# A two-layer graph convolution with a routed feed-forward: where the second product, three rows of w2 and the fills of the lists are placed

## The chip, the cores and the metric

The kernel runs on one core of a Trainium2 chip. The metric is the device time of one execution in microseconds, taken as the median of several runs. Before the change it was 2990.11 us (three runs, 2989.14 to 2997.02). The engines are called TensorE (PE, with its weight loads as PEld), VectorE (DVE), ScalarE (ACT), GpSimd (POOL) and SyncE (SP).

## What is computed

6250 nodes with 256 features, 206,250 directed edges with self-loops (100,000 drawn pairs in both directions, sorted by destination), 8 experts of hidden width 682. Everything is float32 outside.

```python
def conv(z, W, b):                       # norm = dis[src] * dis[dst], dis = 1/sqrt(degree)
    h = z @ W
    msg = h[src] * norm[:, None]
    return jax.ops.segment_sum(msg, dst, num_segments=n) + b
z = jax.nn.relu(conv(_layernorm(x), W1, b1))
z = conv(z, W2, b2)
x = x + z / jnp.maximum(jnp.linalg.norm(z, axis=-1, keepdims=True), 1e-12)
# routed feed-forward on t = _layernorm(x): top 2 of 8 experts, gates normed to 1
h = jax.nn.silu(t @ w1[e].T) * (t @ w3[e].T)
x = x + sum(gate[e] * (h @ w2[e].T))     # over the two chosen experts
```

## The kernel before

The nodes stand in 49 blocks of 128 rows (a 50th is padding). The edges become a matrix of 49 x 49 cells of 128 x 128 counts, so that a layer's sum over edges is a product of the cells with the rows. Rows enter that product as two float16 halves (`parts`: a high part, and the low part that is left), scaled so that they fit. The program of each engine is written out by hand; engines are tied by semaphores alone, and each runs its own list in order. The stages are these.

1. *Start.* Edges are taken apart, degrees counted with one-hot products, x is normalised and multiplied with W1 (`turn`, `times_w`, L893 to L918). The degrees' roots go through DRAM to change their layout (L494 to L497).
2. *Halves.* The largest row sets the scale (`top_row`, L1448 to L1472). Then ScalarE makes all 50 high halves in one loop (L751 to L755) and VectorE the low halves (L1473 to L1478). The prefixes of block 1 (`prefix`, evicted by `keep_prefix`) stand behind these on ScalarE.
3. *The rounds of layer 1* (`rounds`, L994). A round handles one block d of destinations, in seven batches q of seven cells. TensorE builds a batch one ahead (`build`, L972), sums the slots of the next block at q = 1 to 3 (`to_slots`, L960), aggregates (`aggregate`, L989, 14 matmuls) and takes prefixes for the block after that (L932 to L950). ScalarE copies each built batch to float16 (`take_cells`, L764) and evicts the prefixes (L732). VectorE makes the one-hot tiles in the order of `block_hots` (L1517): `cell_hots` for the builds (L1491), `slot_hots` for the slot sums (L1432), window operations between (L1379 to L1424), and `take_sums` (L1502), which adds the self-loops to a finished block. `cell_hots(d + 1, .., 0, 0)` writes the buffer that the builds of batches 4 and 5 read, so it waits for the sixth build. SyncE stores every batch of cells to DRAM (L515). The loop body holds two blocks.
4. *The product of layer 2.* The same loop as in stage 1 runs for the second layer over all 50 blocks: VectorE scales (L1331), TensorE transposes (L896) and multiplies with W2 (L904), ScalarE applies the bias and relu between (L674) and squares (L684), VectorE scales the product (L1336). Then the largest row is found again and the halves are made again (L754, L1477) into the same `parts`.
5. *Layer 2.* `aggregate` again, its cells fetched from DRAM (`fetch_cells`, L527) one block ahead as buffers come free. VectorE finishes each block in place in `acc` (sums with self-loops L1687, bias L1691, norm, residual L1701, layernorm), TensorE routes it, and after each group of blocks (`SIZES`) VectorE chooses experts and places rows (`choose`, `place`), and POOL scatters them into the experts' lists in DRAM (L634). SyncE also brings x again (L539), and pieces of w3 and w2 (`some_weights`).
6. *The lists' ends.* When the last group is placed, POOL writes eight tiles of dummy rows behind the eight lists (L637 to L639), and VectorE works out the schedule of tiles (up to L1830). SyncE loads w1 and most of w3 (L583 to L585) once layer 2's matmuls are over, waits for all scatters, and then loads the first three of six rows of w2 (L590, 591), whose place in `late` has held the buffers of the graph.
7. *Experts.* 106 tiles of 128 rows; SyncE loads a tile (L602), TensorE multiplies in float32 with w1 and w3 (L1143) and w2 (L1160), POOL adds the rows to the output.

There is a branch (`if_left`) for edges that found no slot; it is not taken here, but its code is jumped over.

Of the kernel before, what the change touches and what calls it, by code (L numbers as in the profile page):

```python
# [39 lines left out]
P = 128  # L40
N = 6250
# [57 lines left out]
W13_DMAS, W2_DMAS = 27, 27  # L99
# [3 lines left out]
UN, XU = 5, 6  # L103


def build(nc, x, src, dst, dst_spans, W1, b1, W2, b2, router, w1, w3, w2, out):
    with ExitStack() as ctx:
# [13 lines left out]
        dis_dram = dram("dis_rows", (NBLK, P))  # L121
# [4 lines left out]
        acc = sb("acc", [P, NBLK, D])  # L126

# [20 lines left out]
        assert behind_small + 2 * D + HELD * ROW <= W2_KEPT * NE * D  # L148
# [45 lines left out]
        parts = cflat[:, 0:PARTS * NBLK * D // 2].bitcast(F16).rearrange("p (q b d) -> p q b d", q=PARTS, b=NBLK)  # L194

# [12 lines left out]
        pair_numbers = fixed_buf(P, BF16).rearrange("p (n t) -> p n t", t=2)  # L208
        code = fixed_buf(TILES)
# [22 lines left out]
        dis_hl = count_buf(LO)  # L232
        dis_bt = count_buf(P)
# [16 lines left out]
        dis_unscaled = sb("dis_unscaled", [P, NBLK])  # L250
        idx_ring = sb("idx_ring", [P, SLOTS, JT], I32)
# [10 lines left out]
        near = tiles2[:, 0:near_cols].bitcast(BF16).rearrange("p (c g s t) -> p c g s t", c=CHUNKS, g=CHUNK // 2 + 1, t=2)  # L262
        dis = sb("dis", [P, NBLK])
# [29 lines left out]

        gr_i = hid[:, 0:GQ * GT * P].bitcast(I32)
# [16 lines left out]
        w2s = late.rearrange("p (c n) -> p c n", c=NHC)  # L311
        ps = ctx.enter_context(nc.psum_tensor("ps", [P, 8, 512], F32))
# [7 lines left out]
        psDis = ps[:, 6, 0:NBLK]  # L320
# [6 lines left out]
        psScale = ps[:, 6, 0:1]  # L327
        psSum = [ps[:, 6 + r, 0:D] for r in range(2)]

# [6 lines left out]
        spans_loaded = sem("spans_loaded")  # L336
# [9 lines left out]
        bounds_made = sem("bounds_made")  # L346
        bounds_stored = sem("bounds_stored")
        bounds_loaded = sem("bounds_loaded")
        dis_made = sem("dis_made")
        dis_stored = sem("dis_stored")  # L350
        dis_back = sem("dis_back")
# [37 lines left out]
        left_step = sem("left_step")  # L389
        left_asked = sem("left_asked")  # L390
# [30 lines left out]
        loops_done = sem("loops_done")  # L421
# [22 lines left out]
        out_stored = sem("out_stored")  # L444
# [15 lines left out]

        def acc_block(b):
            return acc[:, bass.ds(b, 1), :].rearrange("p a d -> p (a d)")

# [17 lines left out]
        def _(sp):  # L481
# [11 lines left out]

            sp.wait_ge(dis_made, 1)  # L494
            sp.dma_start(dis_dram.rearrange("b (c n) -> (b c) n", n=LO), dis_hl[0:HI, :]).then_inc(dis_stored, 16)
            sp.wait_ge(dis_stored, 16)
            sp.dma_start(dis_bt[0:NBLK, :], dis_dram).then_inc(dis_back, 16)  # L497
# [5 lines left out]
            def store_u(layer):  # L503

                with sp.Fori(0, NBLK // 2, 1) as i:
                    for r in range(2):
                        sp.wait_ge(parts_made, 2 * i + (NBLK * layer + r + 1))
                        sp.dma_start(dram_block(U[layer], NBLK, i, r).rearrange("p (q d) -> p q d", q=PARTS),
                                     parts[:, :, bass.ds(2 * i + r, 1), :].rearrange("p q a d -> p (q a) d")).then_inc(u_stored[r], 16)

            with sp.Fori(0, NB, 1) as d:
                for q in range(BATCHES):

                    sp.wait_ge(cells_ready, BATCHES * d + (q + 3))
                    sp.dma_start(kept_rows(BATCHES * d + q), cells[q].rearrange("p t n -> p (t n)")).then_inc(cells_stored[q], 16)  # L515
            with if_left(sp, left_regs):
                sp.dma_start(gr_i[0:GP, :], dst_spans).then_inc(spans_loaded, 16)
                sp.wait_ge(bounds_made, 1)
# [4 lines left out]
            with if_left(sp, left_regs):  # L523
                store_u(1)
# [1408 lines left out]
```

## Time and profile before

| | before |
|---|---|
| median of the runs | 2990.11 us |
| the profiled execution | 2996.9 us, of which the span 2994.8 |
| TensorE busy (weight loads) | 2673.9 us, 89% (2163.4, 72%) |
| VectorE, ScalarE, GpSimd busy | 1679.4, 959.7, 270.0 us |
| chain that ended last | TensorE 66%, VectorE 12%, issue 10% |
| mean granted clock of TensorE | 0.961 of full speed |
| moved by DMA | 238.37 MB, 80 GB/s over the span |

Rows of a timeline give the start and the length in us, the engine, the line, the operation with its tiles, how many instructions were merged, and in brackets the idle time ahead of it with what ended that. A row of a group gives the instructions and, behind the bar, their busy time in us, the mean length of one in ns, and the engine's idle time ahead of them. A row of stretches gives the window, its length, and each engine's busy time in it, then the granted clock, the share of the DMA engines, and GB/s.

### The profile page before, as it was taken

How to read it: one execution, taken by the hardware profiler on the slowest of the kernel's cores; microseconds unless marked ns; L12 is line 12 of the kernel's file. 1: busy time of each engine (PE TensorE's matmuls, PEld its weight loads, DVE VectorE, ACT ScalarE, POOL GpSimd, SP SyncE). 2: the span in 40 equal slices, each digit the busy share in tenths (PEclk: the TensorE clock that was granted, in tenths of full speed). 3: DMA queues.
4: the chain of work that ended last, by engine and by line, in shares of the span. 5: the costliest groups of instructions: out<-in, count | busy, mean ns of one | idle time of the engine just before them, and what ended most of it. 6: DMA issues, size and time to landing. Idle time of an engine off the chain costs nothing.

```text
span 2994.8 us, 68822 instructions
## 1 busy us (share of the span) xinstructions
PE 2673.9 (89%) x21976; PEld 2163.4 (72%) x21977; DVE 1679.4 (56%) x3568; ACT 959.7 (32%) x1868; POOL 270.0 (9%) x218
## 2 busy tenths in 40 slices
PE   3873999999999999998599999994799999999998
PEld 2862777777777777776498888883577777777776
DVE  9986787787887877875523333334233333333333
ACT  1544444444444444446411111111122222222221
POOL 0000000000000000000001022214011121111112
PEclk9995999999999999999799999996899999999999
DMA  3000211111111111111166576666222122212221
GB/s 117 0 1 10 75 74 70 74 74 70 74 71 73 74 70 74 74 74 47 47 178 187 170 216 196 184 183 228 57 32 32 31 32 34 32 31 32 33 32 25
DMA packets 163866, 238.37 MB, mean 80 GB/s; under 512 B 19867, under 2 KB 159420, under 8 KB 163056
## 3 DMA queue, kind: packets, MB, share of 16 engines
q1 hardware_dynamic: 136026, 203.50, 21.3%
q0 software_dynamic: 20736, 27.32, 5.3%
q10 hardware_dynamic: 7020, 6.40, 0.6%
q8 instruction: 56, 0.92, 0.1%
q14 instruction: 28, 0.23, 0.0%
HBM read 124.74 MB, written 113.06 MB: 79 GB/s over the span
## 4 chain that ended last, share of the span: by engine, by line
PE 66%; DVE 12%; issue 10%; DVEq 2%; DMA 1%; ACT 1%; POOL 1%; ACTq 0%; SPq 0%; POOLq 0%
PE ps L989 24%; PE ps L1143 16%; PE ps L1160 9%; PE ps L960 3%; PE ps L972 3%; PE ps L1152 2%; DVE late L1491 2%; PE ps L950 2%; DVE late L1403 2%; DVE hid L1397 2%; DVE late L1414 2%; DVE late L1432 2%; PE ps L944 1%; PE ps L932 1%; PE ps L904 1%
## 5 line engine op out<-in xcount | busy, mean ns | idle before, releaser
L989 PE MATMUL ps<-w 128*128 128x256 f16 x9604 | 1136.8, 275 | 39.6 <-DVE tick L1655 32.0
L989 PEld LDWEIGHTS ps<-w 128*128 128x128 f16 x9604 | 930.9, 99 | 157.3 <-issue 38.4
L1143 PE MATMUL ps<-w,tiles 128*128 x1696 | 507.8, 452 | 2.9 <-DVE hid L1837 2.2
L1491 DVE TENSOR_TENSOR late<-late,w 128x1792 bf16<-128x1792 bf16 (+1 forms) x392 | 381.6, 986 | 129.9 <-PE ps L972 122.6
L1143 PEld LDWEIGHTS ps<-w,tiles 128*128 128x128 f32 x1696 | 322.1, 190 | 156.2 <-issue 5.6
L764 ACT CAST w<-ps 128x896 f16<-128x896 f32 x343 | 310.7, 906 | 153.5 <-PE ps L972 146.2
L732 ACT ACTIVATE tiles<-ps 128x392 bf16<-128x392 f32 x294 | 186.0, 633 | 456.8 <-PE ps L950 448.8
L1160 PE MATMUL ps<-late,hid 114*128 x1272 | 298.5, 384 | 3.5 <-DVE tiles L1865 3.5
L1837 DVE TENSOR_TENSOR hid<-hid,ps 128x684 f32<-128x684 f32 x106 | 91.9, 867 | 329.9 <-PE ps L1152 293.8
L634 POOL DMA_INDIRECT expert_lists<-late,pos_i x98 | 96.9, 989 | 1987.5 <-PE ps L989 1629.4
L1160 PEld LDWEIGHTS ps<-late,hid 114*128 114x128 f32 x1272 | 232.9, 190 | 35.5 <-issue 4.1
L647 POOL DMA_INDIRECT out_rows<-tiles,token_i x106 | 164.7, 1554 | 731.6 <-issue 728.5
L972 PE MATMUL ps<-late 128*128 128x128 bf16 x2401 | 200.2, 222 | 25.5 <-DVE late L1491 25.5
L1844 DVE COPY hid<-ps 114x768 f32<-114x768 f32 x106 | 101.5, 958 | 211.6 <-PE ps L1160 211.6
L1687 DVE SCALAR_TENSOR_TENSOR acc<-acc,late,ps 128x256 f32<-128x256 f32 x49 | 23.5, 480 | 323.5 <-PE ps L989 323.5
L972 PEld LDWEIGHTS ps<-late 128*128 128x128 bf16 x2401 | 149.6, 97 | 69.9 <-DVE late L1491 36.4
L843 ACT ACTIVATE hid<-ps 128x684 f32<-128x684 f32 x106 | 78.6, 741 | 251.3 <-PE ps L1143 250.7
L1397 DVE TENSOR_TENSOR hid<-w,late 128x1800 bf16<-128x1800 bf16 x98 | 107.0, 1093 | 84.6 <-PE ps L960 83.9
L960 PE MATMUL ps<-hid,late 128*128 128x100 bf16 x1764 | 116.2, 218 | 31.9 <-DVE late L1432 31.9
L843 ACT ACT_TABLE_LOAD x52 | 66.7, 1283 | 241.5 <-PE ps L1143 241.5
L1432 DVE TENSOR_TENSOR late<-late,w 128x1536 bf16<-128x1536 bf16 x147 | 135.7, 951 | 0.1
L880 PE MATMUL ps<-w 128*100 128x64 bf16 x1616 | 96.9, 216 | 40.3 <-DVE w L1304 40.3
(231 smaller groups left out, 2624.2 us busy)
## 6 DMA issues: line engine op xcount, KB each, us to landing
cells<-w SPq DMA_DIRECT2D x343, 224.0 KB, 1.9
w<-cells SPq DMA_DIRECT2D x343, 224.0 KB, 3.2
tiles<-expert_lists SPq DMA_DIRECT2D x106, 130.0 KB, 2.1
w<-in_w SPq DMA_DIRECT2D x3, 2736.0 KB, 15.5
acc<-in_x SPq DMA_DIRECT2D x1, 6144.0 KB
late<-in_x SPq DMA_DIRECT2D x48, 128.0 KB, 2.1
out_rows<-acc ACTq DMA_DIRECT2D x48, 128.0 KB
late<-in_w SPq DMA_DIRECT2D x24, 114.0 KB
```

The costliest lines, as they stand in the source:

```text
L647: pool.indirect_dma_start(out=out, out_offset=bass.IndirectOffsetOnAxis(ap=token_i[:, r:r + 1], axis=0), in_=yb[:, r, 0:D], in_offset=None ...
L732: nc.scalar.activation(near[:, c, :, 0:NB].rearrange("p g s t -> p g t s"), psPrefix.rearrange("p (g t) s -> p g t s", t=2), ACT.Relu).the ...
L764: nc.scalar.copy(cells[q].rearrange("p t n -> p (t n)"), ps[:, 2 * r:2 * r + 2, :].rearrange("p a n -> p (a n)")[:, 0:CELLS * P]).then_inc ...
L843: nc.scalar.activation(s1.rearrange("p (c n) -> p c n", c=2), ps[:, 0:2, 0:HH], ACT.Silu).then_inc(silu_made, 1)
L960: mm = nc.tensor.matmul(psSlot, slot_hot[j][:, t // 2, :, t % 2], values_buf[:, :, n // 2, :, n % 2], start=n == 0, stop=n == WIN - 1, ski ...
L972: mm = nc.tensor.matmul(ps_cell(r, c), cell_hot[q // 2 % 2][0][:, at // 2, :, at % 2], cell_hot[q // 2 % 2][1][:, at // 2, :, at % 2], sta ...
L989: mm = nc.tensor.matmul(psSum[dr], cells[q][:, c], parts[:, part, q * CELLS + c], start=q == 0 and c == 0 and part == 0, stop=q == BATCHES ...
L1143: mm = nc.tensor.matmul(ps[:, 2 * a + c, 0:HH], xT[:, r, k], w13[:, a, k, bass.ds(e * HP + c * HH, HH)], start=k == 0, stop=k == KC - 1)
L1160: mm = nc.tensor.matmul(ps[:, 6, 0:D], hT[0:HC, c, :], w2s[0:HC, c, bass.ds(e * D, D)], start=c == 0, stop=c == NHC - 1)
L1397: v.tensor_tensor(values_buf[:, q], marks_buf, in_pairs(window_ends[:, q], SC), ALU.mult)
L1432: v.tensor_tensor(slot_hot[j], in_pairs(window_ranks[:, j * THIRD:(j + 1) * THIRD], P), number_pairs(THIRD // 2, P), ALU.is_equal).then_in ...
L1491: ins = v.tensor_tensor(cell_hot[u % 2][a][:, 0:cells_of // 2], at.unsqueeze(2).to_broadcast([P, cells_of // 2, P, 2]), pair_numbers.unsqu ...
```

## The change

- *Scales.* The scale of layer 1's halves comes from the norm of W1 (squares summed on ScalarE and TensorE) and not from the largest row. The halves are made between the prefixes of blocks 0 and 1 instead of in one loop. The degrees' roots are turned on TensorE and not through DRAM. The largest row is still found; with the norms of W2 and b1 it sets the scale of layer 2's halves, from block 1 of the rounds on.
- *The product in the rounds.* In the round of block d, block d - 1 is scaled (ScalarE, q = 0), transposed (TensorE, q = 1), given bias and relu (ScalarE, q = 2), multiplied with W2 (TensorE, q = 3), and its self-loop part (`rest`) and high half are made (ScalarE, q = 4); VectorE makes the low half late in `block_hots`. SyncE stores the rest to DRAM. The halves of layer 2 (`parts2`) take the memory of `acc`.
- *Layer 2* reads `parts2`. SyncE brings each block's rest back, and VectorE adds it to the sum in a ring of four blocks (`z_ring`), from which the rows are also stored.
- *Weights.* w1 and a part of w3's first half come in 23 pieces each during layer 2. The first three rows of w2 go to where `parts2` lay, right behind the rest of w3.
- *Lists' ends.* SyncE and ScalarE each write four of the eight dummy tiles by plain DMAs; GpSimd writes none.

Cut to the core; the removed stage 4 and the code of the branch are left out:

```diff
 SyncE
+            def store_rest(b, r):
+                sp.wait_ge(rest_made, b + 1)
+                sp.dma_start(rest_rows(b), rest_now[r]).then_inc(rest_stored[r], 16)
...
+                    if q == 5 and not first:
+                        store_rest(d - 1, 1 - dr)
...
+            def fetch_rest(d, r, first=False):
+                if not first:
+                    sp.wait_ge(sums_taken, d + (1 + NB))
+                sp.dma_start(rest_back_ring[:, r], rest_rows(d)).then_inc(rest_back[r], 16)
...
             def some_weights(k, c, n):
...
+                sp.dma_start(w13[:, 0, :, bass.ds(w1_piece * k, w1_piece)], w1_src[:, :, bass.ds(w1_piece * k, w1_piece)]).then_inc(w13_loaded, 16)
+                sp.dma_start(w13[:, 1, 0, bass.ds(first_piece * k, first_piece)], w3_src[:, 0, bass.ds(first_piece * k, first_piece)]).then_inc(w13_loaded, 16)
...
             sp.wait_ge(cells_used, BATCHES + 2 * NB * BATCHES)
-            for k in range(KC):
-                sp.dma_start(w13[:, 0, k], w1_src[:, k]).then_inc(w13_loaded, 16)
-            sp.dma_start(w13[:, 1, 0], w3_src[:, 0]).then_inc(w13_loaded, 16)
+            sp.wait_ge(sums_taken, 2 + 2 * NB)
+            first_left = first_piece * turns
+            sp.dma_start(w13[:, 1, 0, first_left:], w3_src[:, 0, first_left:]).then_inc(w13_loaded, 16)
             sp.dma_start(w13[:, 1, KC - 1, 0:W3_KEPT], w3_src[:, KC - 1, 0:W3_KEPT]).then_inc(w13_loaded, 16)
-            sp.wait_ge(sums_taken, 2 + 2 * NB)
-            sp.wait_ge(x_used, NB)
+            for c in range(W2_KEPT):
+                sp.dma_start(w2_rows(c), w2_src[:, c]).then_inc(w2_loaded, 16)
+            sp.wait_ge(fill_ready, 1)
+            fill(sp, 0)
+            wait_rows_stored(sp)
             for g, size in enumerate(SIZES):
                 sp.wait_ge(scattered[g], 32 * size)
-            for c in range(W2_KEPT):
-                sp.dma_start(w2s[0:HC, c], w2_src[:, c]).then_inc(w2_loaded, 16)
...
+        def fill(eng, part):
+            for e in range(part, NE, 2):
+                row = eng.value_load(ering_i[0:1, 0, e:e + 1], min_val=0, max_val=NE * REGION - P)
+                eng.dma_start(lists[bass.ds(row, P), :], yb[:, e % 2]).then_inc(fills_landed, 16)

 ScalarE
+            act.wait_ge(scale_made, 1)
+            highs(0, 2)
+            for c in range(CHUNKS):
+                keep_prefix(0, c, first=True)
+                highs(2 + 2 * c, 2)
+            highs(14, 8)
+            keep_slots(0, 0, first=True)
+            for c in range(CHUNKS):
+                highs(22 + 4 * c, 4)
+                keep_prefix(1, c)
+            highs(46, NBLK - 46)
+            act.wait_ge(top_spread, 1)
+            root(3, limits[:, 3:4], psScale)
...
+            def keep_product(b, r, stores):
+                gate(act, agg_times_w, b + 2)
+                gate(act, rest_scaled, b + 1)
+                gate(act, rest_stored[r], stores * 16 + 16)
+                nc.scalar.activation(rest_now[r], psM_now[r], ACT.Copy, scale=rest_scale[:, bass.ds(b, 1)]).then_inc(rest_made, 1)
+                nc.scalar.activation(half2(0, b), psM_now[r], ACT.Copy, scale=scale2[:, bass.ds(b, 1)]).then_inc(high2_made, 1)
...
+                    if q == 0 and not first:
+                        scale_agg(d - 1)
+                    if q == 2 and not first:
+                        cut_agg(d - 1, 1 - dr)
+                    if q == 4 and not first:
+                        keep_product(d - 1, 1 - dr, stores)

 TensorE, in rounds
+                    aggregate(q, BATCHES * d + q, d, dr)
+                    if q == 1 and not first:
+                        turn_agg(d - 1, 1 - dr)
+                    if q == 3 and not first:
+                        agg_times(d - 1, 1 - dr)

 VectorE
+            def low2(b, r):
+                gate(dve, high2_made, b + 1)
+                v.scalar_tensor_tensor(half2(1, b), psM_now[r], scale2[:, bass.ds(b, 1)], half2(0, b), ALU.mult, ALU.subtract).then_inc(parts2_made, 1)
...
                     take_sums(d - 1, 1 - dr)
+                    scale_rest(d - 1)
...
                     cell_hots(d + 1, 1 - dr, 0, 1)
+                if not first:
+                    low2(d - 1, 1 - dr)
                 if bucket:
                     hit(d + 2)
...
             def take_sums_late(b):
                 dve.wait_ge(cells_used, BATCHES * (b + 2) + NB * BATCHES)
-                v.scalar_tensor_tensor(acc[:, b], acc[:, b], column(scaled_loops, b), psSum[b % 2], ALU.mult, ALU.add).then_inc(sums_taken, 1)
+                dve.wait_ge(rest_back[b % 2], 16 * (b // 2 + 1))
+                if b >= ZR:
+                    dve.wait_ge(out_stored[b % ZR], 16 * (b // ZR))
+                v.tensor_tensor(z_row(b), rest_back_ring[:, b % 2], psSum[(b + 1) % 2], ALU.add).then_inc(sums_taken, 1)
```

## Rows read from the trace of the kernel before

**Rows 1.** Stretches: halves, rounds, layer 2; then clock, DMA share, GB/s.

```profile
225.00:300.00 75.00, 27.54 (x203) 17.50 (x204) 50.65 (x95) 31.33 (x69) 0.00 (x0) 0.56 0.03 10
300.00:1250.00 950.00, 892.73 (x9426) 720.28 (x9425) 751.97 (x1028) 442.07 (x643) 0.00 (x0) 0.98 0.20 73
1700.00:2000.00 300.00, 289.02 (x2653) 258.59 (x2651) 97.53 (x470) 45.90 (x161) 46.62 (x48) 0.99 0.64 188
```

**Rows 2.** Groups of instructions in the rounds, 300 to 1250 us.

```profile
L972 PE MATMUL ps<-late 128*128 128x128 bf16 x2100 | 174.7, 221 | 22.2 <-DVE late L1491 22.2
...
L960 PE MATMUL ps<-hid,late 128*128 128x100 bf16 x1536 | 100.6, 216 | 29.0 <-DVE late L1432 29.0
...
L1508 DVE SCALAR_TENSOR_TENSOR late<-late x42 | 6.4, 152 | 0.0
```

**Rows 3.** One block of the rounds in order of time.

```profile
803.82 0.77 PE L960 MATMUL ps<-hid,late 128*128 128x100 bf16 x12 [0.67 <-DVE late L1432]
...
814.07 0.58 PE L972 MATMUL ps<-late 128*128 128x128 bf16 x7
...
814.93 0.91 ACT L764 CAST w<-ps 128x896 f16<-128x896 f32 x1
...
817.82 1.09 DVE L1403 TENSOR_TENSOR late<-tiles,w 128x1800 bf16<-128x1800 bf16 x1
...
825.43 0.77 PE L960 MATMUL ps<-hid,late 128*128 128x100 bf16 x12 [0.67 <-DVE late L1432]
```

**Rows 4.** Timeline from the end of the rounds to layer 2.

```profile
1360.22 3.22 PE L989 MATMUL ps<-w 128*128 128x256 f16 x28
...
1368.82 1.18 PE L896 MATMUL ps<-ident,tiles 128*128 128x128 f32 x4 [5.38 <-issue]
...
1472.39 7.83 PE L989 MATMUL ps<-w 128*128 128x256 f16 x57 [31.96 <-DVE tick L1655]
```

**Rows 5.** Timeline from the end of layer 2 to the experts.

```profile
2041.81 4.75 PE L989 MATMUL ps<-w 128*128 128x256 f16 x42
...
2090.94 1.12 SPq L591 DMA_DIRECT2D late<-in_w  x3
...
2103.01 28.54 SPq L602 DMA_DIRECT2D tiles<-expert_lists  x4
...
2114.30 0.66 PE L1133 MATMUL ps<-ident,tiles 128*128 128x128 f32 x2 [41.87 <-DMA tiles<-expert_lists]
```

**Rows 6.** VectorE's sums of three blocks that follow one another in the rounds.

```profile
757.30 0.48 DVE L1502 SCALAR_TENSOR_TENSOR acc<-acc,late,ps 128x256 f32 x1
780.41 0.47 DVE L1502 SCALAR_TENSOR_TENSOR acc<-acc,late,ps 128x256 f32 x1
802.42 0.47 DVE L1502 SCALAR_TENSOR_TENSOR acc<-acc,late,ps 128x256 f32 x1
```

**Rows 7.** Timeline ahead of the rounds.

```profile
245.17 20.05 ACT L754 ACTIVATE w<-acc,late  x50
...
289.11 2.58 PE L989 MATMUL ps<-w 128*128 128x256 f16 x14 [0.33 <-ACT w L764]
```

**Rows 8.** Timeline of layer 2's product stage and of the halves.

```profile
1404.65 1.03 PE L904 MATMUL ps<-late,tiles 128*128 128x256 f32 x4
...
1405.52 0.38 PE L896 MATMUL ps<-ident,tiles 128*128 128x128 f32 x2
...
1405.76 1.13 PE L904 MATMUL ps<-late,tiles 128*128 128x256 f32 x4
...
1442.69 2.41 DVE L1477 SCALAR_TENSOR_TENSOR w<-acc,late,w  x5 [1.24 <-ACT w L754]
```

**Rows 9.** DMA issues of the page: count, KB each, median us to landing.

```profile
w<-cells SPq DMA_DIRECT2D x343, 224.0 KB, 3.2
tiles<-expert_lists SPq DMA_DIRECT2D x106, 130.0 KB, 2.1
```

**Rows 10.** A stretch within the longer block of rows 6.

```profile
760.00:764.00 4.00, 4.00 (x37) 2.97 (x36) 3.40 (x5) 0.67 (x2) 0.00 (x0) 0.75 0.15 57
```

More of the change, by code:

```diff
@@ L546, in _ @@
             for r in range(2):
+                sp.wait_ge(rest_stored[r], 16 * (rests(r) + 1))
+            for r in range(2):
+                fetch_rest(r, r, first=True)
                 fetch_x(r, r, first=True)
             fetch_block(1)
+            w1_src = w1.rearrange("(k p) n -> p k n", p=P)
             w3_src = w3.rearrange("(k p) n -> p k n", p=P)
@@ new lines, in _, with keep_prefix @@
+            with act.Fori(0, NBLK // 2 - 2, 1) as i:
+                in_turn(i)
+            in_turn(NBLK // 2 - 2, last=True)
+            for r in range(2):
+                product_of(r, NBLK - 2 + r)
+                squares(r, NBLK - 2 + r)
+            act.wait_ge(norms_summed, 1)
+            nc.scalar.activation(norms_of_w[:], psNorms, ACT.Sqrt).then_inc(norms_rooted, 1)
+            root(2, dis_hl[0:HI, 0:LO], count_row[0:HI, :])
+            def keep_prefix(b, c, first=False):
+                gate(act, prefix_made, CHUNKS * b + (c + 1))
+                if c == 0 and not first:
+                    gate(act, hits_made, b)
+                nc.scalar.activation(near[:, c, :, 0:NB].rearrange("p g s t -> p g t s"), psPrefix.rearrange("p (g t) s -> p g t s", t=2),
+                                     ACT.Relu).then_inc(prefix_kept, 1)
@@ L837, in _ @@
                     exps(POSTS[b])
+            act.wait_ge(fill_ready, 1)
+            fill(act, 1)
             def silu(n):
@@ new lines, in _ @@
+            turn(0, 0)
+            with pe.Fori(0, NBLK // 2 - 1, 1) as i:
+                for r in range(2):
+                    turn(1 - r, 2 * i + (r + 1))
+                    times_w(r, 2 * i + r)
+                    for q in range(CB):
+                        count((EARLY + q) % 2, 2 * CB * i + (CB * r + EARLY + q))
+            turn(1, NBLK - 1)
+            for r in range(2):
+                times_w(r, NBLK - 2 + r)
+            pe.wait_ge(weights_squared, 3)
+            nc.tensor.matmul(psNorms, ones[:], squares_of_w[:], start=True, stop=True).then_inc(norms_summed, 1)
@@ new lines, in _ @@
+            for c in range(CHUNKS):
+                prefix(0, c, first=True)
+            pe.wait_ge(tops_made, 1)
+            nc.tensor.transpose(psTop, left_col[:], ident[:]).then_inc(tops_turned, 1)
+            for j in range(3):
+                to_slots(0, j, first=True)
+            for c in range(CHUNKS):
+                prefix(1, c)
+            pe.wait_ge(product_out, 2 + NBLK)
+            build(0, 0, 0)
+            pe.wait_ge(top_made, 1)
+            nc.tensor.matmul(psScale, ones[0:1, :], top_row[:, 0:1], start=True, stop=True).then_inc(top_spread, 1)
@@ new lines, in _ @@
+            rounds(0, 0, first=True)
+            pe.wait_ge(root_taken, 3)
+            with pe.Fori(0, (NB - 3) // 2, 1) as i:
+                rounds(2 * i + 1, 1)
+                rounds(2 * i + 2, 0)
+            rounds(NB - 2, 1, bucket=False)
+            pe.wait_ge(left_asked, 1)
+            pe.wait_ge(slots_kept, NB)
+            nc.tensor.matmul(psLeft, ones[:], left_col[:], start=True, stop=True).then_inc(left_summed, 1)
+            rounds(NB - 1, 0, bucket=False, slots_of_next=False, last=True)
@@ new lines, in sum_more @@
+            def sum_more(r, first, last):
+                with pe.If_lt(bound_regs[2 * (r // PAIR)], bound_regs[2 * (r // PAIR) + 1]):
+                    with pe.Fori(first + 1, last + 1, 1):
+                        n = pe.snap(steps)
+                        pe.wait_ge(more_hot_ready, n + 1)
+                        pe.wait_ge(more_added, n + 1)
+                        for j in range(JT):
+                            for q in range(PARTS):
+                                mm = nc.tensor.matmul(psMore, more_hot[:, j], rows[:, r, j, q * D:(q + 1) * D],
+                                                      start=j + q == 0, stop=j == JT - 1 and q == PARTS - 1)
+                        mm.then_inc(more_summed, 1)
+                        pe.reg_add(steps, steps, 1)
```

1223 lines of the change are left out of this document (633 added, 590 removed).

## The prediction, written before the changed kernel had run

> **What bounds the kernel now.** I read the stages first [rows 1]: in the rounds of layer 1 and in layer 2 TensorE is busy 94% and 96% of the time at full clock, so work that is added to it there costs what it takes; ahead of the rounds (225 to 300 us) it is busy 37% and its clock averages 0.56, so there a chain of waits sets the pace. Then the groups in the rounds [rows 2]: in 950 us TensorE waits 29.0 + 22.2 us for VectorE's one-hot tiles, 1.2 us a block. Then one block in order of time [rows 3], where the reader sees a closed loop. TensorE goes from the slot sums (803.82) to the sixth build (814.07, over at 814.65 by seven tiles of 0.58), 10.8 us; that frees the buffer on which VectorE waits, and VectorE works without a pause to the slot one-hots, which release the next slot sums at 825.43, 10.8 us more. So a block is 21.6 us, and either engine's added work in its half of the loop lengthens it. Last the gaps between stages [rows 4, 5]: 1363.4 to 1472.4 and 2046.6 to 2114.3 us, with TensorE idle or in small steps.
>
> The profiled execution took 2996.9 us (2994.8 of span and 2.1 around it), 6.8 above the median of the three runs (2990.1). I make the sum on the profile and take it off the median.
>
> **1. Layer 1's product leaves its own stage.** Before, the last aggregation ends at 1360.22 + 3.22 = 1363.44 and layer 2 starts at 1472.39 [rows 4]: 109 us for scaling, transposes, product, norm and halves of 50 blocks. After, only block 48 is left behind the rounds: its sum 0.48 [rows 6], a scaled copy 0.40 (50 in 20.05, [rows 7]), transposes 0.38, two relu pieces as two such copies, 0.8, product 1.03 [rows 8], and a hand-over of 0.28 each, as from build to copy (814.65 to 814.93, [rows 3]): 4.5 us. Then TensorE jumps over the unused branch; before, it came out of the same kind of jump 5.4 us after its last matmul (1368.82). That makes 9.9. SyncE fetches layer 2's first tile only behind the store of block 48's rest, which one more scaled copy makes at +5.2, and a fetch lands in 3.2 us [rows 9]: 8.4, hidden beside the jump, and late next if the jump is shorter. I take a gap of 10: **-99** (-95 to -104). The tile fetches, formerly hidden beside the product stage, now stand in this gap.
>
> **2. The same work goes into 49 rounds.** TensorE gets two transposes and four f32 matmul passes a block. In the product stage they occupy 0.24 us (1405.52 to 1405.76) and 0.87 us (1404.65 to 1405.52) [rows 8]: 1.1, and I add 0.05 for two more waits. Both stand between the slot sums and the sixth build, in TensorE's half. VectorE gets the low half, 0.48 us (five in 2.41, [rows 8]), and a one-column scaling, 0.15 as the one there now [rows 2] or less where they overlap, both in its half: 0.6. The low half needs ScalarE's high half: tile copy from 814.93, 0.91, then two scaled copies of 0.40 end near 816.7, before VectorE comes to that place at 817.82, so no wait. ScalarE's other additions (scaling, relu: 1 us) lie in its idle time; the scaling waits for the sum that VectorE takes just ahead of the slot one-hots, and behind it in ScalarE's order stand a prefix eviction and the copy of tile 2, which TensorE asks for only after the slot sums and two whole aggregations. If that cover went, each microsecond of it would cost 46 in all. So 1.75 us x 46 blocks = 80, plus 1.1 for each of the last two, which wait only on TensorE: 83. Bounds: 1.1 x 48 = 53 if VectorE's part found slack, and 83 plus the clock.
>
> The clock: blocks come 22.0 and 21.6 us apart, but about every fourth 23.1 (757.30 to 780.41, then 802.42) [rows 6], and in it the granted clock is 0.75 on average just behind the two waits for VectorE (stretch 760 to 764, [rows 10]); that is a fall to 1.2 GHz for part of it. The price is 1.1 us for one block in four. The change lengthens these waits by about 0.6 us. I take falls in every second block, 0.29 us a block more, **+13**; bounds 0 and every block (+40). Rounds: **+96**.
>
> The Trainium skill speaks against this step: "TensorE: Matmul & The Clock Gate", section "A second HAM failure mode: psum-queue depth-cycling", says that short idles between groups of matmuls make the clock swing and that throughput pays for each swing. By it every block would pay, which is the second rival; the trace so far shows one in four.
>
> **3. Before the rounds.** Before, ScalarE made all 50 high halves in one run of 20.05 us (245.17, [rows 7]), and the second block's prefixes stood behind it; the first aggregation came at 289.11. After, scales come from norms of the weights, so the halves start before the largest row is known and stand in ScalarE's waits between prefix evictions; the round trip of the degrees through DRAM becomes a transpose. VectorE still has 50 x 0.48 = 24 us of low halves. It was busy 50.7 us of these 75 [rows 1], so at best the 24 idle ones go; against it stand a few small operations at the front (the norms' root now comes ahead of the counts' root, on ScalarE and in VectorE's order), some 2.5 us by my estimate, and low halves that wait for high halves made between evictions. I take 15 us for the first aggregation, between a gain of 6, if most low halves stay in the chain, and the 24 less 2; then 1 us is lost for the five small operations on the limits behind block 0: **-14** (-5 to -22). The three new squares of weights stand where ScalarE waits for TensorE anyway: 0.
>
> **4. Layer 2.** TensorE's work is the same; it was busy 289 of 300 us with DMA at 0.64 [rows 1]. A block takes 11.7 us (1472.39 to 2046.56 for 49, [rows 4, 5]) and moves 2.2 MB at 188 GB/s. New on SyncE's queue per block are 131 KB of rests and half of a 243 KB and a 41 KB piece of weights: 273 KB. A tile's refill has a block's time. I take **+4** for the stalls behind the routing groups becoming longer, from 0 to +20.
>
> **5. The lists' ends.** Before, SyncE passed its wait for the last scatters at 2090.94 and only then issued three rows of w2; POOL's eight fills followed the scatters, so the first tile was asked for at 2103.01 and, behind w2, let TensorE start at 2114.30 [rows 5]. After, those rows go to memory that is free once layer 2's last sums are taken, and are issued some ten microseconds behind its end at 2046.6; at the old pace (2090.9 to 2114, 23 us) they are in at 2080. The fills need only the schedule's counts and go out on SyncE and ScalarE, idle then, beside POOL's last scatters. Next late is the wait for the scatters, 2090.9 as before: tile asked for at 2091.5, landed 2.1 us later [rows 9], TensorE at 2093.8: **-20** (-12 to -23). The experts are unchanged.
>
> **Sum:** -99 + 96 - 14 + 4 - 20 = -33: 2964 on the profile, **2957** on the median.
>
> **Rivals.**
> - *VectorE's part and the clock cost nothing* (the low half slips into a wait). For it: VectorE is busy only 752 of 950 us [rows 1]. Against: its idle time lies ahead of the sixth build, and the low half behind it, where the loop has no pause. Rounds +53: 2914. Chance 0.15.
> - *The clock falls in every block.* For it: the fall follows the longer of the idle pairs, and all become longer than those that fall now. Against: one in four so far. Rounds +123: 2984, hardly to be told from before. By the Trainium skill's rule in step 2 it would be this one. Chance 0.17.
> - *Slower: layer 2 becomes bound by its transfers.* Place: SyncE's one queue, where rests and weight pieces stand between tile fetches. Price: if the added 273 KB came on top at the 188 GB/s of that stage [rows 1], 1.45 us a block, 71 us in 49: 2957 - 4 + 71 = 3024. It decides the sign from 33/49 = 0.7 us a block. Against: the share is 0.64, so the same engines would carry 188/0.64 = 290 GB/s, and 2.5 MB in 11.7 us are 212. The Trainium skill, "DMA: Bandwidth & Descriptors", "Rules for kernel authors", says to coalesce small transfers and calls those below 64 KB mostly overhead; the 41 KB pieces break it, and no run shows yet what they cost. Chance 0.13.
> - The forecast: 0.55, itself 2930 to 2978.
>
> **How the numbers follow.** A measurement of this kernel can tell 0.3%, 9 us. Faster by more: 0.53 of the forecast's 0.55, the first rival's 0.15, half of the second's (0.08) : 0.76. Within: 0.02, 0.07 and 0.02: 0.11. Slower: 0.02 of the second, 0.11 of the third: 0.13. The range goes from the first rival (2914) to the upper edge of the second (2992); outside are half of the first and the third.
>
> **What would show it.** In the profile after: the spacing of VectorE's sums in the rounds (23.8 on average by the forecast, 22.9 by the first rival beside 25 by the second), the granted clock there; TensorE's two waits for VectorE growing from 1.2 towards 1.8 us a block; 10 us between the last aggregation of layer 1 and the first of layer 2; 11.8 us a block in layer 2 (over 12.4 is the slower rival); the first expert tile some 47 us behind layer 2's end. I am wrong if the rounds grow by less than 60 or more than 125 us, or layer 2 by more than 20.

## The result, and the profile after

The changed kernel takes 2965.7 us (median of 4 runs, 2964.2 to 2969.1), the kernel before beside it 2993.3: ratio 0.991, 95% interval 0.9894 to 0.9927. That is faster, by 27.6 us, inside the range and 8.7 above the predicted 2957. The profiled execution took 2964.2 us (span 2961.9); against the profile of before the span is 32.9 shorter (the pair that was profiled lies 5 us further apart than the medians), and it divides by stages so (VectorE's sums in the rounds are the marks; before, the first and last stood at 314.8 and 1363.7):

| stage, us | before | after | difference | predicted |
|---|---|---|---|---|
| to the first sum of the rounds | 314.8 | 298.2 | -16.6 | -14 |
| rounds, first to last sum | 1048.9 | 1133.7 | +84.8 | +96 |
| last sum to layer 2's first matmul | 108.7 | 10.2 | -98.5 | -99 |
| layer 2 | 574.2 | 585.9 | +11.7 | +4 |
| its end to TensorE's first expert tile | 67.7 | 49.5 | -18.2 | -20 |
| experts | 880.5 | 884.4 | +3.9 | 0 |

A stage can differ by some us between two executions without any edit to it: layer 2 took 580.5 to 590.0 us in the eight profiles of kernels that share the changed kernel's layer 2.

Stretches of after, to be held against [rows 1] (same columns): in the rounds and in layer 2 the clock is a hundredth lower, and layer 2 moves 215 GB/s at a share of 0.71.

```profile
225.00:300.00 75.00, 44.70 (x365) 30.88 (x366) 58.59 (x112) 36.99 (x80) 0.00 (x0) 0.65 0.08 29
300.00:1250.00 950.00, 879.85 (x8989) 709.87 (x8988) 714.29 (x1029) 470.24 (x797) 0.00 (x0) 0.97 0.20 73
1700.00:2000.00 300.00, 283.08 (x2575) 252.63 (x2576) 94.44 (x464) 44.03 (x157) 54.80 (x57) 0.98 0.71 215
```

TensorE's groups with a wait in the rounds of after, 300 to 1250 us, as [rows 2]: the old two waits are as long as they were, 20.0 and 29.9 us, and a third stands beside them, 21.2 us for the marks, which VectorE makes and TensorE's next prefixes read (L1078 waits for L1548).

```profile
L1118 PE MATMUL ps<-late 128*128 128x128 bf16 x1945 | 161.9, 221 | 20.0 <-DVE late L1614 20.0
L1106 PE MATMUL ps<-hid,late 128*128 128x100 bf16 x1440 | 96.4, 220 | 29.9 <-DVE late L1601 29.9
L1078 PE MATMUL ps<-w,less_upper 128*128 128x294 bf16 x239 | 71.8, 300 | 21.2 <-DVE w L1548 21.2
```

In the kernel before, the same prefixes stood in a group with 6.1 us of idle time ahead of it, 0.14 us a block; now it is 0.53.

```profile
L932 PE MATMUL ps<-w,less_upper 128*128 128x294 bf16 x258 | 77.3, 300 | 6.1
```

One undisturbed block of after in order of time, as [rows 3]. From the slot sums (732.21) to the sixth build's start (743.53) it is 11.32 us where it was 10.25; from that build's end (744.11) to the next slot sums 11.25 where it was 10.78. The low half (L1634) stands in the second part, between VectorE's one-hot tiles and window operations, and holds up the next instruction by 0.39 us; the scaling of one column (L1629) holds up the slot one-hots by 0.07.

```profile
732.21 0.77 PE L1106 MATMUL ps<-hid,late 128*128 128x100 bf16 x12 [0.74 <-DVE late L1601]
...
743.53 0.58 PE L1118 MATMUL ps<-late 128*128 128x128 bf16 x7
...
747.28 0.48 DVE L1634 SCALAR_TENSOR_TENSOR acc<-ps,scale,acc 128x256 f32 x1
747.67 1.09 DVE L1572 TENSOR_TENSOR late<-tiles,w 128x1800 bf16<-128x1800 bf16 x1
...
752.68 0.31 PE L1078 MATMUL ps<-w,less_upper 128*128 128x294 bf16 x1 [0.55 <-DVE w L1548]
...
754.28 0.15 DVE L1629 SCALAR_TENSOR_TENSOR rest_scale<-late,scale  x1
754.35 1.82 DVE L1601 TENSOR_TENSOR late<-late,w 128x1536 bf16<-128x1536 bf16 x2
...
755.36 0.76 PE L1106 MATMUL ps<-hid,late 128*128 128x100 bf16 x12 [0.74 <-DVE late L1601]
```

Three sums of after that follow one another, as [rows 6]: 23.56 and 24.62 us apart. Undisturbed blocks are 23.15 and 23.57 us in turn; in every eight, three are longer (25.1, 24.6, 24.4), and the mean is 23.89.

```profile
753.89 0.47 DVE L1624 SCALAR_TENSOR_TENSOR acc<-acc,late,ps 128x256 f32 x1
777.45 0.47 DVE L1624 SCALAR_TENSOR_TENSOR acc<-acc,late,ps 128x256 f32 x1
802.07 0.48 DVE L1624 SCALAR_TENSOR_TENSOR acc<-acc,late,ps 128x256 f32 x1
```

End of the rounds in after, as [rows 4]: the last aggregation ends at 1431.65 and layer 2 starts at 1442.16, released by its first tile, which SyncE asked for at 1438.84, 1.4 us behind the store of block 48's rest; VectorE came out of the unused branch at 1441.43.

```profile
1428.43 3.22 PE L1136 MATMUL ps<-w 128*128 128x256 f16 x28
...
1434.53 2.08 PE L1153 MATMUL ps<-late,tiles 128*128 128x256 f32 x4 [0.90 <-ACT tiles L872]
...
1437.41 0.35 SPq L576 DMA_DIRECT2D rest_rows<-tiles  x1
...
1438.84 4.19 SPq L615 DMA_DIRECT2D w<-cells  x6
1441.43 0.06 DVE L1840 MEMSET tick<- 128x1 f32 x1 [3.04 <-issue]
...
1442.16 1.22 PE L1136 MATMUL ps<-acc,w 128*128 128x256 f16 x5 [5.56 <-DMA w<-cells]
```

One routing group inside layer 2 of after, in order of time. SyncE issues nothing from 1590.1 to 1598.46, while VectorE makes the group's choices and, behind them, the residual that SyncE waits for (8.2 us); then come a fetch of x, a rest and four pieces of weights, and only at 1603.15 the next tile, for which TensorE waits until 1606.38.

```profile
1588.21 1.87 SPq L615 DMA_DIRECT2D w<-cells  x2
...
1598.46 0.35 SPq L627 DMA_DIRECT2D late<-in_x  x1
...
1598.98 0.35 SPq L633 DMA_DIRECT2D w<-rest_rows  x1
1599.56 0.35 SPq L657 DMA_DIRECT2D w<-in_w  x1
...
1601.25 1.22 SPq L660 DMA_DIRECT2D w<-in_w  x1
...
1603.15 4.04 SPq L615 DMA_DIRECT2D w<-cells  x7
...
1606.38 1.81 PE L1136 MATMUL ps<-acc,w 128*128 128x256 f16 x15 [3.03 <-DMA w<-cells]
```

There are five such groups. Behind the longest stalls the clock fell too (at 1891 and at 1990; its mean is 0.69 from 1889 to 1900): 56 matmuls took 8.49 us there, and 6.27 two blocks later.

```profile
1893.72 8.49 PE L1136 MATMUL ps<-acc,w 128*128 128x256 f16 x56 [4.07 <-DMA w<-cells]
...
1907.22 6.27 PE L1136 MATMUL ps<-acc,w 128*128 128x256 f16 x56
```

The lists' ends in after, as [rows 5]: w2's three rows go out at 2035.81, the fills at 2057.0 on two queues, the last scatter at 2065.44; the first tile is asked for at 2075.54 and used at 2077.54, 49.5 us behind layer 2's end (2028.04).

```profile
2023.29 4.75 PE L1136 MATMUL ps<-acc,w 128*128 128x256 f16 x42
...
2035.81 1.71 SPq L690 DMA_DIRECT2D acc<-in_w  x3
...
2057.04 3.81 SPq L507 DMA_DIRECT2D expert_lists<-tiles  x4
...
2065.44 1.59 POOL L734 DMA_INDIRECT expert_lists<-late,pos_i  x1 [0.30 <-issue]
...
2075.54 1.73 SPq L705 DMA_DIRECT2D tiles<-expert_lists  x2
...
2077.54 0.69 PE L1312 MATMUL ps<-ident,tiles 128*128 128x128 f32 x2 [23.68 <-DMA tiles<-expert_lists]
```

### The profile page after: what moved, and what is told of

Read it like the earlier page. It is cut to its first block, busy times and chain, and to the rows that moved or that the text cites. A ratio compares the mean times of both kernels' runs of the same rounds, so it can differ in the third digit from the quotient of the medians.

```text
span 2961.9 us, 68329 instructions
## 1 busy us (share of the span) xinstructions
PE 2681.4 (91%) x21969; PEld 2171.5 (73%) x21970; DVE 1631.9 (55%) x3515; ACT 961.7 (32%) x1869; POOL 262.5 (9%) x210
## 3 DMA queue, kind: packets, MB, share of 16 engines
q1 hardware_dynamic: 160096, 216.84, 23.1%
## 4 chain that ended last, share of the span: by engine, by line
PE 71%; DVE 13%; issue 9%; DVEq 2%; ACT 2%; DMA 1%; SPq 0%; POOL 0%; POOLq 0%; ACTq 0%
PE ps L1136 27%; PE ps L1322 17%; PE ps L1339 10%; PE ps L1106 3%; PE ps L1118 3%; PE ps L1331 2%; PE ps L1096 2%; DVE late L1583 2%; DVE late L1572 2%; DVE late L1601 2%; PE ps L1090 2%; PE ps L1153 1%; PE ps L1078 1%; ACT tiles L821 1%; DVE w L1483 1%
## 5 line engine op out<-in xcount | busy, mean ns | idle before, releaser
L1136 PE MATMUL ps<-w 128*128 128x256 f16 x4802 | 601.6, 279 | 9.4 <-issue 9.4
L1136 PE MATMUL ps<-acc,w 128*128 128x256 f16 x4802 | 546.9, 275 | 21.3 <-DMA w<-cells 21.3
L1136 PEld LDWEIGHTS ps<-acc,w 128*128 128x128 f16 x4802 | 473.1, 99 | 79.3 <-DMA w<-cells 16.4
L1136 PEld LDWEIGHTS ps<-w 128*128 128x128 f16 x4802 | 464.2, 100 | 74.8 <-issue 16.7
L821 ACT ACTIVATE tiles<-ps 128x392 bf16<-128x392 f32 x294 | 185.2, 630 | 328.4 <-PE ps L1096 328.3
L1875 DVE TENSOR_TENSOR late<-w,ps 128x256 f32<-128x256 f32 x49 | 20.6, 421 | 338.5 <-PE ps L1136 338.5
L1118 PEld LDWEIGHTS ps<-late 128*128 128x128 bf16 x2401 | 149.7, 98 | 71.4 <-DVE late L1614 37.7
L1339 PE MATMUL ps<-acc,hid 114*128 x636 | 162.9, 392 | 3.5 <-DVE tiles L2054 3.5
L1339 PE MATMUL ps<-late,hid 114*128 x636 | 154.8, 379 | 0.0
```

The lines of the kernel that those rows point to most:

```text
L821: nc.scalar.activation(near[:, c, :, 0:NB].rearrange("p g s t -> p g t s"), psPrefix.rearrange("p (g t) s -> p g t s", t=2), ACT.Relu).the ...
L1118: mm = nc.tensor.matmul(ps_cell(r, c), cell_hot[q // 2 % 2][0][:, at // 2, :, at % 2], cell_hot[q // 2 % 2][1][:, at // 2, :, at % 2], sta ...
L1136: mm = nc.tensor.matmul(psSum[dr], cells[q][:, c], of[:, part, q * CELLS + c], start=q == 0 and c == 0 and part == 0, stop=q == BATCHES - ...
L1339: mm = nc.tensor.matmul(ps[:, 6, 0:D], hT[0:HC, c, :], w2_rows(c)[:, bass.ds(e * D, D)], start=c == 0, stop=c == NHC - 1)
```

## Experiments

All but before_filled change the changed kernel; each was timed beside the kernel before, whose median was 2989.9 to 2994.2.

**product_twice: TensorE's half of the loop.**

```diff
 agg_times
+                for _ in range(2):
                     for k in range(KC):
                         mm = nc.tensor.matmul(psM_now[r], zT_now[:, k], gw[:, 1, k], ...)
```

> Layer 2's four matmul passes stand twice in every block of the rounds (the second writes the same values again). Theory, TensorE's added work is on the closed loop of the rounds: 0.87 us more in each of 46 blocks and in the two last, first to last sum of the rounds 1133.7 + 42 = 1175 us, total 2965.7 + 42 = 3007 (2998 to 3016). Rival, TensorE's added work slips into its waits for VectorE (1.8 us a block): under 10 us more, 2966 to 2975.

2996.4 us, ratio 1.0015 (1.0006 to 1.0024); rounds 1164.9, +31.2. Undisturbed blocks became 24.01 and 24.44, +0.86 each: TensorE's work counts in full, as by the theory, though the total lies 1.6 us under its range. That the sum is 42 - 11 has a reason that neither side had: longer blocks became rarer, 10 of 46 and by 1.65 us (25.66 for 24.01), although TensorE waits as long as before (29.8, 21.4 and 20.6 us in 40 blocks).

**early_low: VectorE's half.**

```diff
 TensorE, in rounds
-                    if q == 3 and not first:
+                    if q == 2 and not first:
                         agg_times(d - 1, 1 - dr)
 ScalarE, in block_cells: keep_product at q == 3, between keep_prefix 3 and 4, no longer at q == 4
 VectorE, in block_hots
                     values(d + 2, 0)
+                if not first:
+                    low2(d - 1, 1 - dr)
                 if not last:
                     cell_hots(d + 1, 1 - dr, 0, 0)
...
-                if not first:
-                    low2(d - 1, 1 - dr)
```

> The product a block's seventh earlier, its evictions behind the fourth prefix, and the low half moved on VectorE to just ahead of its idle time before the sixth build. Theory, the low half's 0.48 us is VectorE's part of the loop: blocks 0.45 us shorter, 21 us in 46, total 2945 (2938 to 2952), and TensorE's wait for the marks (0.53 us a block) falls under 0.15. Rival, VectorE's part costs nothing and the blocks are longer by the clock alone: 2961 to 2970, the falls of the clock in 3 blocks of 8 as before.

2949.3 us, ratio 0.9859 (0.9844 to 0.9874); rounds 1112.7, -21.0. Undisturbed blocks are 22.75 and 23.18, 0.40 shorter. TensorE's waits of early_low, 350 to 1350 us (total, times, longest), have lost the one for the marks:

```profile
PE ps L1108 <- DVE late L1603: 31.2, 42, 0.7
PE ps L1120 <- DVE late L1616: 21.6, 42, 0.7
PE ps L1080 <- DVE w L1550: 0.2, 1, 0.2
```

So VectorE's part was on the path. The falls of the clock stayed (mean block 23.47).

**early_all: the rest of VectorE's half.**

```diff
 VectorE, in block_hots (on top of early_low)
-                if not first:
-                    take_sums(d - 1, 1 - dr)
-                    scale_rest(d - 1)
                 if slots_of_next:
                     slot_hots(d + 1, 0)
+                if not first:
+                    take_sums(d - 1, 1 - dr)
+                if slots_of_next:
                     slot_hots(d + 1, 1)
...
+                    scale_rest(d - 1)
                     low2(d - 1, 1 - dr)
 ScalarE: scale_agg at q == 1, no longer at q == 0
```

> As early_low, and the block's sum and the one-column scaling are taken out of the stretch ahead of the slot one-hots (the sum behind the first third of them, the scaling into the idle time). Theory, every microsecond between the sixth build and the slot one-hots counts: another 0.45 us a block, 0.9 in all, 41 us, total 2924 (2914 to 2934). If the falls of the clock follow the length of TensorE's waits, they become rarer too, up to 0.5 us a block more: 2901 to 2914. Rival, TensorE alone is the bound by then: no better than early_low, about 2945; if VectorE never mattered, 2965.

2899.8 us, ratio 0.9696 (0.9683 to 0.9709); rounds 1067.3, -66.4. Blocks are 22.29 and 22.72, 0.86 shorter than undisturbed ones of the changed kernel, and none is longer: the granted clock is 1.00. The total lies 1 us under the lower of the theory's two ranges; of the 66 us, 46 blocks of 0.86 are 40 and the falls of the clock 25 (by filled_waits, below). The waits of early_all in the same stretch are half of what they were:

```profile
PE ps L1120 <- DVE late L1616: 23.5, 44, 1.6
PE ps L1108 <- DVE late L1603: 12.4, 44, 0.3
```

**filled_waits and before_filled: what the clock costs.**

```diff
 build, q == 2 (8 times); to_slots, j == 0 (8); prefix, c == 0 (5, in before_filled 2)
+                    nc.tensor.matmul(to, less_upper[:], less_ones[:], start=True, stop=True, ...)
                     pe.wait_ge(...)   # for VectorE
```

> TensorE's three waits for VectorE in a block of the rounds (0.74, 0.73 and 0.54 us) are partly filled with idle work: 8, 8 and 5 matmuls of 128x128 by 128 columns, whose result the next ones overwrite. Theory, TensorE's idle time in these waits is what lets the clock fall: the longer blocks (3 in 8, on average 0.53 us a block) become at most 1 in 8, the rounds 1133.7 - 20 = 1114 us, total 2946 (2938 to 2952). Rival, the falls come from elsewhere in the block (product_twice had fewer with the same waits): 3 in 8 stay, total 2963 to 2972.

> The kernel before, with TensorE's waits for VectorE in its rounds partly filled with idle work (8, 8 and 2 matmuls of 128x128 by 128 columns, overwritten by the next ones). Theory, the longer blocks there (1 in 4, on average 0.37 us a block) come from TensorE's idle time as they do after the change: they go, 46 blocks lose 17 us, total 2993.3 - 17 = 2976 (2970 to 2980). Rival, those of the kernel before have another cause: 2990 to 2998.

filled_waits: 2940.3 us, ratio 0.982 (0.9807 to 0.9833). Every block is 23.15 or 23.57, as the undisturbed ones of the changed kernel, and the rounds take 1108.3, -25.4. before_filled: 2974.9, ratio 0.9947 (0.9933 to 0.996); every block 21.6 or 22.0, rounds 1032.6, -16.3. The stretch 350 to 1350 us of filled_waits, columns as in [rows 1], has the full clock where the changed kernel had 0.97 in it:

```profile
350.00:1350.00 1000.00, 974.62 (x10576) 803.10 (x10574) 769.72 (x1112) 507.28 (x858) 0.00 (x0) 1.00 0.20 74
```

In before_filled the clock of the same stretch is 1.00 as well, for 0.98. The falls come from TensorE's idle time in these waits: work that computes nothing, put there, removes them all in both kernels.

**tiles_first: layer 2's queue.**

```diff
 SyncE, in layer 2
-                        fetch_block(2 * k + (2 * first + r + 2))
+                        fetch_block(2 * k + (2 * first + r + 2), 4)
+                        fetch_block(2 * k + (2 * first + r + 3), 0, 4)
                         fetch_x(...)
                         fetch_rest(...)
                     some_weights(k + first, c, k)
```

> Layer 2's fetches of rows of x and of the rest, and the weight pieces, are issued behind the first four tiles of the next block instead of ahead of them. Theory, TensorE's 15.8 us of waits for tiles inside layer 2 come from SyncE, which stands 8.2 us behind each routing group waiting for VectorE's residual and then issues five transfers ahead of the next tile: the waits fall under 3 us and with them the slower stretches behind them, layer 2 (586 us) loses 15 to 20, total 2948 (2944 to 2953). Rival, the transfers themselves crowd each other (205 to 215 GB/s where 187 were): the waits stay, 2962 to 2969.

2940.6 us, ratio 0.9828 (0.9815 to 0.9841), a little more than the theory asked; layer 2 564.4, -21.5, and its clock no longer falls. TensorE's waits in layer 2 of tiles_first, 1440 to 2005 us: the one for tiles is left at the very start alone.

```profile
PE ps L1268 <- DVE late L1916: 8.6, 5, 1.7
PE ps L1138 <- DMA w<-cells: 5.3, 1, 5.3
```

In the changed kernel, 1442 to 2028 us, it was 21.3 us, of which 5.6 at the start:

```profile
PE ps L1136 <- DMA w<-cells: 21.3, 6, 5.6
PE ps L1266 <- DVE late L1914: 8.6, 5, 1.7
```

And in the kernel before, whose tile fetches at the start had landed beside the product stage:

```profile
PE ps L989 <- DMA w<-cells: 7.3, 5, 3.3
```

The transfers did not crowd each other; the tiles were asked for late.

**w13_late: the weight pieces undone.**

```diff
 SyncE: some_weights without the pieces of w1 and w3[:, 0]; behind layer 2's last tiles
+            for k in range(KC):
+                sp.dma_start(w13[:, 0, k], w1_src[:, k])...
+            sp.dma_start(w13[:, 1, 0], w3_src[:, 0])...
```

> The pieces of w1 and w3 that came in during layer 2 are loaded in whole rows behind its last tiles again; their memory is free as it is. Theory, in layer 2 they only stand on SyncE's queue behind the routing groups: layer 2 586 - 5 = 581 us, while at its end some 5.6 MB more at 400 GB/s end about 2071, ahead of the last scatters' landing at 2074, and move w2's rows a little: total 2958 to 2968. Rival, the loads at the end delay the scatters and the first tile by their own time, 14 us: total 2975 to 2980.

2952.3 us, ratio 0.9871 (0.9856 to 0.9886): better than either expectation. Layer 2 took 570.5, -15.4 (waits for tiles 11.3, of which 5.8 at its start), and the first tile came 57.3 us behind its end, 7.8 later: the weights at the end were 6.5 MB more and not 5.6, the last scatter landed 14.7 us after its issue (8.5 in the changed kernel), and the last fill on SyncE's queue, which ended SyncE's wait, 21.7 (13.2). So this part of the change cost more in layer 2 than it brought at its end.

**fills_pool and w2_late: the lists' ends, one part undone in each.**

```diff
 fills_pool
 GpSimd, behind its scatters
+            for e in range(NE):
+                pool.indirect_dma_start(out=lists, ..., in_=yb[:, e % 2], ...).then_inc(fills_landed, 16)
 SyncE, ScalarE
-            fill(sp, 0)
-            fill(act, 1)
 w2_late
 SyncE, behind the wait for the last scatters
+            for c in range(W2_KEPT):
+                sp.dma_start(w2_rows(c), w2_src[:, c]).then_inc(w2_loaded, 16)
```

> The eight dummy tiles are written by GpSimd behind its last scatter again, all else as in the changed kernel. Theory, fills were a term of their own at the lists' ends: eight by 1.27 us behind 2067.0 and 7 us until they land, the first tile asked for at 2085 instead of 2075.5, total 2965.7 + 10 = 2976 (2972 to 2980). Rival, they hide beside the scatters' landing: 2964 to 2969.

> The first three rows of w2 are asked for only behind the last scatters again, all else as in the changed kernel. Theory, the first tile stands behind them on the DMA engines as before, 10.8 us instead of 2.0 from its issue to TensorE: total 2974.5 (2971 to 2978). Rival, the fills were all of the gain and the tile lands as soon: 2964 to 2968.

fills_pool: 2964.5 us, ratio 0.991 (0.9895 to 0.9925), no different from the changed kernel, as by the rival; in its profile the first tile comes 54.2 us behind layer 2's end, 4.7 later, which the interval of the times neither shows nor excludes. w2_late: 2977.7, ratio 0.995 (0.9939 to 0.9962), as by the theory, the first tile 65.9 behind, 16.4 later. In w2_late the tile, asked for at 2068.81 right behind w2's rows, reached TensorE 18.8 us later:

```profile
2066.06 1.08 SPq L695 DMA_DIRECT2D acc<-in_w  x3
2068.81 1.77 SPq L705 DMA_DIRECT2D tiles<-expert_lists  x2
2087.65 0.66 PE L1312 MATMUL ps<-ident,tiles 128*128 128x128 f32 x2 [40.08 <-DMA tiles<-expert_lists]
```

Most of the gain at the lists' ends is w2's. The two do not add up (21.1 us for a gain of 18.2), no run undoes both, and in w2_late the tile is asked for 2.8 us behind w2's rows, where it was 12.1 in the kernel before. How the 18.2 us divide stays open.

**highs_first: ahead of the rounds.**

```diff
 ScalarE, ahead of the rounds
-            highs(0, 2)
+            highs(0, NBLK)
             for c in range(CHUNKS):
                 keep_prefix(0, c, first=True)
-                highs(2 + 2 * c, 2)
...
```

> Ahead of the rounds ScalarE makes all 50 high halves in one run, before the first prefix eviction, as the kernel before did; the scales still come early. Theory, it is the interleaving that shortened this stage: the first block's prefixes stand behind 20 us of halves and VectorE's next work behind them, first sum of the rounds at 298 + 14 = 312 us, total 2980 (2972 to 2986). Rival, the early scales alone gave it: first sum within 4 us of 298, total 2962 to 2970.

2980.3 us, ratio 0.9963 (0.9949 to 0.9978); first sum at 313.4, +15.2. In highs_first the first prefix eviction (L821) stands behind the run of halves, at 240.4; in the changed kernel it was at 222.6:

```profile
220.45 20.04 ACT L835 ACTIVATE w<-acc,late 128x256 f16<-128x256 f32 x50 [4.76 <-DVE late L1530]
240.40 0.60 ACT L821 ACTIVATE tiles<-ps 128x392 bf16<-128x392 f32 x1
```

This is not the order of the kernel before, although the expectation says so. There block 0's six prefixes were evicted from 220.81 on, ahead of the run of halves at 245.17 ([rows 7]), and only block 1's stood behind it:

```profile
220.81 0.63 ACT L732 ACTIVATE tiles<-ps 128x392 bf16<-128x392 f32 x1 [7.90 <-issue]
```

So the run shows that, with early scales, the order of ScalarE's work decides 15.2 us. What the early scales alone would give in the order of before, no run shows.

**early_all_tiles, and the same with w13_late's edit.**

> early_all and tiles_first in one kernel. Theory, they act in different stages and add up: 2899.8 - 25.1 = 2874.7 (2868 to 2882). Rival, one takes from the other (TensorE without a pause in the rounds changes the clock in layer 2, or the fetches were late for another reason): 2885 or more.

> early_all_tiles with w1 and w3 loaded behind layer 2's last tiles, as in w13_late. Theory, the pieces cost time in layer 2 only because they stood between a wait of SyncE and the next tile; with the tiles ahead of them they cost nothing, and the later load costs the first expert tile some 4 to 8 us: 2877.0 + 6 = 2883 (2878 to 2888). Rival, the pieces take transfer time from the tiles wherever they stand: layer 2 another 5 to 15 us shorter, total 2862 to 2874.

early_all_tiles joins the two edits: 2877.0 us, ratio 0.9611 (0.9598 to 0.9623), rounds 1067.4 and layer 2 564.5. It beats both kernels, by 117 and 89 us. With the weights late as well, early_all_tiles_late: 2881.7, ratio 0.9627 (0.9614 to 0.964); layer 2 564.4, not shorter, first tile 57.1 us behind its end instead of 49.7. Both totals lie in the ranges of their theories. With the tiles ahead of them the pieces cost layer 2 nothing.

## Why the prediction was right, step by step

- *The sum, -33 on the profile*: -32.9, and that it is met so closely is luck. The rounds came out 11 lower than forecast, layer 2 and the experts 8 and 4 higher, the smaller terms took up the rest, and by the medians it is -27.6.
- *Product stage, -99*: -98.5, the gap 10.2 us, by another limit than the one named. The profile ends the gap with the fetch of layer 2's first tile, which I had done at +8.4 and called late next; it came at +10.5 behind the last aggregation, since SyncE took 1.4 us from the store to the fetch, which I had put at nothing, and the product took 2.08 us at a granted clock of 0.51 where I had 1.03. TensorE's own jump, 5.4 us behind its last matmul as before, would have ended at 1442.0, 0.2 us earlier: both limits lie together.
- *Rounds, +96*: +84.8, and the two filled kernels split it. Without falls of the clock 46 blocks take 1003.0 us before and 1074.5 after: +71.4, 1.55 a block where I had 1.75 (80). The block shows the two halves of the loop longer by 1.07 (predicted 1.15) and 0.47 (0.6); product_twice and early_low confirm each. VectorE's term was too large because I added up lengths, while neighbouring instructions overlap: from start to start the low half costs 0.39 (0.40 came back when it was moved) and the scaling of one column 0.07. The last two blocks cost 4.3, not 2.2. The clock cost 16.3 us before and 25.4 after: +9.1 for my +13. That this term is near rests on two errors that offset each other: a fall costs 1.5 us and not 1.1 (the block of 23.1 stands in the place of one of 21.6, not of 22.0), and they became less frequent than I took, three in eight and not one in two. 71.4 + 4.3 + 9.1 = 84.8.
- *TensorE's waits growing from 1.2 to 1.8 us a block*: in total yes (71.1 us in 40 blocks, 1.78), but not by the old two becoming longer. VectorE's added work showed as a third wait, the one for the marks, from 0.14 to 0.53 us.
- *Ahead of the rounds, -14*: -16.6. How it divides between the early scales and the interleaving isn't shown: highs_first costs 15.2, but puts block 0's prefixes where the kernel before did not have them. Nor does a run show the 2.5 us for operations at the front and the 1 us for the limits.
- *Layer 2, +4*: +11.7, within its range of 20, the term that was sized worst. Place and mechanism were the predicted ones (stalls behind the routing groups), but I did not count that six transfers of half a microsecond and more, two of them new weight pieces and one a rest, would be issued between SyncE's wait and the next tile: TensorE's waits for tiles inside the stage went from 7.3 to 15.7 us. Nor did I count the clock, which fell once in layer 2 before and twice after, the rest of the difference. Without the pieces it is 570.5, as in before_filled (570.2).
- *Lists' ends, -20*: -18.2; the division was wrong. I gave the fills 12 us (2090.9 to 2103.0, [rows 5]) and w2 8.7. Undone alone they cost 4.7 and 16.4: in the kernel before w2's rows also delayed the fills, which stood beside them (the last one landed 6.8 us after its issue, in fills_pool 2.4).
- *Experts, 0*: +3.9, not explained. The other kernels with the change had 881 to 888, before_filled 878.5; the spacing of tiles is 8.13 before and 8.15 after, and 2.7 of the 3.9 stand behind the start of the last tile.

The rivals. That VectorE and the clock are free is refuted by early_low, early_all and filled_waits. That the clock falls in every block did not come true, it fell in three of eight; its reason, TensorE's short pauses, is shown by filled_waits and before_filled. The Trainium skill's page "TensorE: Matmul & The Clock Gate", section "A second HAM failure mode: psum-queue depth-cycling", names such pauses as the cause; the trace agrees on that, but not every pause paid: with the same waits product_twice had longer blocks in 10 of 46. Which pauses are paid for isn't settled. The slower rival had the right queue and too high a price: it took the 188 GB/s of the stage as a limit, and the stage then moved 215. Layer 2 came to 12.0 us a block, short of its 12.4. The Trainium skill's rule against transfers below 64 KB ("DMA: Bandwidth & Descriptors", "Rules for kernel authors") did not decide either: the 41 KB pieces, undone only together with those of 243 KB, cost something only where they stood ahead of a tile, and early_all_tiles carries them for nothing (layer 2 564.5 us with them, 564.4 without).

## What to carry to other kernels

In a loop that two engines close, find where one frees the other, and put added work in the idle stretch ahead of that point: the same instructions, moved, were worth 66 us here, 40 by the shorter blocks and 25 by the clock. A short wait of TensorE can cost more than its length, and filling it with idle matmuls tells by how much. On a queue that issues in order, look at what stands between a wait and the transfer that TensorE needs next: order, not bandwidth, made layer 2 late.

## What the runs showed of the hardware

- The clock's price isn't monotonic in TensorE's work: with 0.86 us more work in each block and equal waits the rounds grew by 31 us, not 40, since falls became rarer (10 in 46 blocks for 18), though each cost more (1.65 us for 1.4).
- 16 to 25 us of the rounds vanish when the waits for VectorE are filled with matmuls that compute nothing, in both kernels.
- How long a plain write of a dummy tile takes to land goes by what was asked for ahead of it: 2.0 to 3.6 us in w2_late, where no rows of w2 were, up to 13.2 in the changed kernel behind w2's three rows, and up to 21.7 in w13_late behind whole rows of w1, w3 and w2.
- One and the same layer 2 took from 580.5 us (w2_late, no fall of the clock in it) to 589.8 (early_all, five falls, each behind the wait at a routing group).
